# Attention projections: the former batch's normalization stands earlier in the order of ScalarE and VectorE

**Trace summary.** The page is one execution under the profiler, slowest core; times in us unless marked ns, Lnnn a source line. Parts: engine busy times, 40 slices in busy tenths (PEclk is TensorE's granted clock), DMA queues, the critical chain, the costliest instruction groups (busy, mean ns, idle before and its releaser), DMA issues. The chain is left out here.

```text
span 5887.2 us, 94545 instructions
## 1 busy us (share of the span) xinstructions
PE 4830.7 (82%) x27420; PEld 2067.9 (35%) x27420; DVE 4834.7 (82%) x10599; ACT 3730.0 (63%) x5401; POOL 1092.0 (19%) x1593
## 2 busy tenths in 40 slices
PE   6979798998979797959998544438888888878878
PEld 3343434343433434326665222201111111115555
DVE  6777776868687777758888688879999999988868
ACT  5656656556656565634444577768888888875533
POOL 0001010100000000001111000024444444435511
PEclk8989899998989898979999766655555555559999
DMA  0000000000000000001111233331111111125522
GB/s 26 1 9 8 9 8 9 8 6 11 1 16 1 16 1 8 1 30 38 43 41 39 95 126 122 116 105 49 49 50 50 50 50 49 49 69 171 175 82 71
DMA packets 198911, 273.62 MB, mean 46 GB/s; under 512 B 13989, under 2 KB 157989, under 8 KB 192454
## 3 DMA queue, kind: packets, MB, share of 16 engines
q1 hardware_dynamic: 181190, 252.90, 13.6%
q10 hardware_dynamic: 17408, 16.78, 0.8%
HBM read 151.14 MB, written 118.49 MB: 46 GB/s over the span
## 5 line engine op out<-in xcount | busy, mean ns | idle before, releaser
L717 DVE TENSOR_REDUCE at_nmax<-at_ps_t 128x1 f32<-128x512 f32 x2048 | 1337.1, 686 | 352.6 <-PE at_ps_t L366 338.0
L538 ACT ACTIVATE at_probsT<-at_ps_s 128x1024 f32<-128x1024 f32 x1024 | 992.3, 1021 | 622.5 <-PE at_ps_s L398 622.5
L366 PE MATMUL at_ps_t<-at_qkT 108*128 108x512 bf16 x2048 | 821.9, 402 | 39.2 <-DVE at_nmax L717 24.0
L2130 DVE SCALAR_TENSOR_TENSOR sc_decayed<-sc_da,sc_state 128x256 f32<-128x256 f32 x2048 | 775.5, 424 | 9.4 <-ACT sc_da L2085 8.4
L2092 ACT ACTIVATE sc_xd<-sc_ps_du,sc_bt 128x512 f32<-128x512 f32 x1024 | 649.8, 692 | 178.0 <-PE sc_ps_du L2033 178.0
L2140 DVE CUSTOM_DVE_ANT_0 sc_state<-sc_xd,sc_decayed 128x256 f32<-128x256 f32 x2048 | 756.5, 409 | 0.0
L1998 POOL TENSOR_SCALAR sc_xd<-sc_xd 128x1024 f32<-128x1024 f32 x512 | 532.2, 1040 | 804.6 <-ACT sc_xd L2092 804.6
L2022 PE MATMUL sc_da<-sc_parts,sc_sel 24*128 24x512 bf16 x1024 | 567.0, 610 | 120.5 <-DMA sc_sel<-sc_sel 84.5
L2033 PE MATMUL sc_ps_du<-sc_parts,sc_sel 24*128 24x512 bf16 x1024 | 565.1, 609 | 112.1 <-ACT sc_xd L2092 112.1
L388 PE MATMUL at_ps_s<-at_qkT 108*128 108x512 bf16 x2048 | 620.7, 387 | 15.1 <-ACT at_probsT L538 11.7
L2085 ACT ACTIVATE sc_da<-sc_da,sc_a_col 128x1024 f32<-128x1024 f32 x512 | 563.2, 1100 | 0.4 <-PE sc_da L2022 0.4
(11 more groups left out here) (316 smaller groups left out, 7590.0 us busy)
## 6 DMA issues: line engine op xcount, KB each, us to landing
dt_parts<-si_pt SPq DMA_DIRECT2D x64, 384.0 KB, 2.6
du_parts<-si_pu SPq DMA_DIRECT2D x64, 384.0 KB, 3.2
sc_parts<-dt_parts SPq DMA_DIRECT2D x128, 192.0 KB
sc_parts<-du_parts SPq DMA_DIRECT2D x128, 192.0 KB
u_tok<-si_ut SPq DMA_DIRECT2D x8, 2048.0 KB, 8.3
y<-sc_yo SPq DMA_DIRECT2D x256, 64.0 KB
so_yin<-y SPq DMA_DIRECT2D x32, 512.0 KB
so_uin<-u_tok SPq DMA_DIRECT2D x32, 512.0 KB
```

Of the source, the lines that this page charges most:

```text
L366: nc.tensor.matmul(ps_t[c][:], qkT[0:KP, hd, t * P:(t + 1) * P], qkT[0:KP, H + hd, c * HALF:(c + 1) * HALF], start=True, stop=True).then_i ...
L538: nc.scalar.activation(probsT[:, c % RING, :], ps_s[c % 2][:], ACT.Exp).then_inc(s_exp, 1)
L717: nc.vector.tensor_reduce(nmax[:, par, c, t:t + 1], ps_t[c][:], AX_X, ALU.max, negate=True).then_inc(s_max, 1)
L2130: nc.vector.scalar_tensor_tensor(decayed[:, ch], da[q % 2][:, j % 2, ch], DECAY_MIN, state[:, (j - 1) % SRING, ch], ALU.max, ALU.mult).the ...
```

**Starting point.**

- median of 3 runs: 5890.93 us (5889.37 to 5892.2)
- profiled execution: 5888.94 us, span 5887.2 us
- TensorE busy: 4830.7 us, 82% of the span
- VectorE busy: 4834.7 us, 82%
- ScalarE busy: 3730.0 us, 63%
- GpSimd busy: 1092.0 us, 19%

**Reference program.**

```python
h_tan = log_map0(h, curv)                  # a factor per row: arcsinh(n)/n with n = |row|
q, k, v = heads(h_tan @ wq.T + bq), heads(h_tan @ wk.T + bk), heads(h_tan @ wv.T + bv)   # 16 heads of 16
# q, k: exp map per head, space and time part; logits = -(space_dot - time_dot)/4
attn = softmax(logits); out = (attn @ v) @ wo.T + bo
x1 = layernorm(h + out)                    # over the 256 columns, eps 1e-5
```

**Patch.** ScalarE's square root for the former batch moves from t = 2 to t = 0, behind the copy of turned tile 3. VectorE's reciprocal moves from t = 3 to t = 1, and the pairs of normalized row tiles from t = 4, 5, 6, 7 to t = 1, 2, 3, 4. At each t they stay behind the sum of squares and ahead of the head factors. Instructions, shapes and counts are the same.

```diff
@@ ScalarE, projections(b, before) @@
-                    if t == 2 and before:
+                    if t == 0 and before:
                         deviations(b - 1)
@@ VectorE, sequence(b, before, more) @@
-                    if before and t == 3:
+                    if before and t == 1:
                         scales(b - 1)
-                    if before and 4 <= t:
-                        for n in range(2 * (t - 4), min(2 * (t - 3), TB)):
+                    if before and 1 <= t <= 4:
+                        for n in range(2 * (t - 1), 2 * t):
                             normed(n)
```

**Outcome.** New time over old: 0.9971, so close to no change.

The changed kernel takes 5872.32 us (median of 8 runs, 5869.88 to 5875.26), the kernel before 5889.54 in the same comparison (8 runs, 5885.89 to 5892.2): ratio 0.9971, 95% interval 0.996 to 0.9982, that is 17.2 us or 0.29% less. 5872 was forecast. The profiled execution took 5870.62 us.

The account below looks back on a forecast made before the run. VectorE was taken as the bound from t = 5 of the projections in batches 1 to 7. 5888.94 - 13.9 (order) - 5.0 (start of the heads) = 5870.0; the median's 2.0 above gives 5872 us, range 5866 to 5881.

Parts of the forecast that it names:

- Three pairs leave the path: Projections, batches 1 to 7: three normalization pairs leave VectorE's path from t=5, saving 1.98 us a batch, 13.9 in all.
- No cost at t = 1 to 3: Projections: reciprocal and pairs fit into VectorE's waits for TensorE; cost zero, with 0.14 us to spare at t=1.
- Root, store, the wait of 1.27 us: Projections: root fits ScalarE's 2.37 us gap, earlier x1 store is worth zero, VectorE's 1.27 us wait for ScalarE stays.
- So the packing hands on whatever it is given: Packing, last reduction to first row maximum: stays about 40.6 us however early a batch arrives.
- the one place where the clock of TensorE enters: Start of the heads, first row maximum to second joined maximum: only there would TensorE's clock matter.
- The start of the heads: First row maximum to second joined maximum: batch 0's 24.12 us in batches 1 to 7, net gain 5.0 us.
- a sign of being wrong: The forecast would be wrong if, among other signs, the start of the heads stayed at 25 us.
- The sum: Whole kernel: 13.9 us from the order plus 5.0 from the start of the heads, forecast 5872 us.

Follow-up runs that it names:

- the two separate runs: Changed kernel with the store of x1 released later, by the eviction of t = 7: 5871.53 us; kernel before with only the root moved: 5889.28 us.
- the second trace: The changed kernel run again without edit, for another trace: 5871.34 us, ratio 0.9968.
- With the clock held up: Extra unread products on TensorE where it idled: 5849.37 us added to the changed kernel, 5862.04 us added to the kernel before.

**Why the prediction was right.**

*Three pairs leave the path*: right. 1.98 us a batch were taken from batch 0, 1.92 was the spacing; 1.92 to 1.95 were measured in the seven batches, 13.5 us in all. In batch 7 the eviction of t = 5 comes 0.28 us later than before, so 13.2 are left. Batch 0's stretch of 8.45 is 0.06 shorter than the 8.51 of batches 1 to 6. Batch 7, which like batch 0 stands outside the program's loop over batches, has 8.45 too; why is open. The spacing was the better source.

*No cost at t = 1 to 3*: right to the last bracket, 0.14 us to spare at t = 1. It holds only with the root at t = 0: left at t = 2, VectorE waits 1.72 us. Moving the root gains nothing alone, and without it most of the gain is gone (5885 us, not 5872).

*Root, store, the wait of 1.27 us*: right; the two separate runs show no effect of the first two.

*"So the packing hands on whatever it is given"*: wrong as a rule, and with it that the start of the heads is "the one place where the clock of TensorE enters". In the kernel before every packing took 40.6 us. The window of 5 us that ends 1.7 us before the first row maxima, as shown above, had a clock of 1.00 there in seven of eight batches and 0.78 in the last. In the changed kernel four of eight packings are 0.6 to 1.3 us longer, and the two longest, of batches 5 and 7, have 0.50 in that window.

*The start of the heads*: forecast as batch 0's 24.12 us in every batch, net 5.0 us gained. The step did not hold. In the first trace batches 1 to 7 gain 4.0 us and the packing takes 3.7 back; in the second trace 1.9 us are left of both. Batches 1, 5 and 7 stay at about 25 us, which the prediction had named as a sign of being wrong; the lengths run from 23.4 to 25.1 us, in other batches each time. The rule of the Trainium skill ("TensorE: Matmul & The Clock Gate", Part 1, "What's actually happening"), that the clock is set by how busy the array has been of late, spoke against my step. The traces agree: the same batch 1 of the same kernel has 25.08 us at a clock of 0.66 in one and 23.52 at 0.71 in the other, and more work on TensorE raised its clock at the start of the heads from 0.66 to 0.93 and shortened the whole.

*The sum*: 17.2 us measured, 18.9 forecast. 13.2 of it are the order, shown by the stretch in each batch. Of the other 4 us, packing and start of the heads hold 0.3 in the first trace and 1.9 in the second. In the first traces the last normalization moves from 2560.87 to 2546.03, 14.8 us, and 3.5 us more come from later phases that weren't touched. These phases take from 3320.5 to 3328.5 us in the thirteen traces of this document, so their 3.5 us say nothing of the change. With the clock held up 12.7 us are left by the medians and 13.8 by the traced ends of attention. That fits a share of the clock in the other 4 us, but doesn't show it; where they lie is open. That the number was met to 0.3 us is luck: the term of 5.0 us for the start of the heads gave 0.3 to 1.9, and the kernel before stands at 5889.54 here, 1.4 below the median that the forecast started from.

```profile
2546.03 2.68 DVE L889 TENSOR_SCALAR at_att<-at_hbo,at_mv,at_rstd 128x256 f32<-128x256 f32 x8
```

**What to carry to other kernels.**

In a loop of row tiles look for the tile from which an engine no longer waits; work that nobody needs soon belongs ahead of it, where the brackets are, and the sum of the brackets says how much fits. Take the cost of a stretch from the spacing of starts, and check it on an iteration that lacks the work. When gains of a few us in one stage don't add up in the total, look for a clock behind it: compare the orders once with TensorE kept busy, and compare the end of the stage in the traces and not the total alone, since phases that were not touched scatter too (by 8 us here).

**What the runs showed of the hardware.**

In batch 1 of the changed kernel TensorE's clock is at 0.82 in the last 35 us of the packing, where TensorE is busy for 21.63 us, and at 0.66 at the start of the heads. Work that nobody reads, put where TensorE idled, brought these to 0.99 and 0.93 and took 23 us off the median of 5872, 0.4% (20 off the mean). In the traces attention ends 24.7 us sooner; over eight batches the starts of the heads are 22.2 us shorter and the packings 3.4.

The extra products ahead of the packing, 12 in the code and 24 instructions in the trace, take 12.2 us and end where the first pack is turned, without idle time between, and the packing still takes 40.6 us. TensorE, changed kernel with extra products, batch 1:

```profile
363.04 12.23 PE L486 MATMUL at_ps_o<-at_wqkvT,identf 128*128 128x512 f32 x24 [2.49 <-issue]
375.12 1.06 PE L504 MATMUL at_ps_t<-identb,at_pack 128*108 128x128 bf16 x16
```

And a small delay can stand in the total as three times its length: the root left late costs 0.56 us a batch, 3.9 in all, and stands as 13 us; against the two traces of the changed kernel, 4.4 and 6.0 us of it lie in packing and start of the heads.
